# Dense mixture of experts: three of eight experts scaled on ScalarE and summed on TensorE

## The diff under test

Per tile, ScalarE copies experts 0 to 2 from PSUM, each scaled by its column of `SEL`, into a ring of four tiles in SBUF (`GY`). TensorE sums these three into the bank of the bias, by matmuls with the identity as weights that accumulate onto the bias matmul (`bias_and_scaled`). It does this for tile n-3 behind the expert matmuls of tile n, and for the last three tiles at the end. VectorE adds experts 3 to 7 in a new order: 4, 5, 6, 7, and then 3, which waits for ScalarE's reads of the same bank. ScalarE's copies of the transposed gates are split in two pairs, behind its first and its second tile.

```diff
--- before.py
+++ after.py
@@ -40,6 +40,7 @@
 SHIFT_LEAD = 6
 FP = 4
 MASKED = -1e30
+ON_ACT = 3
 
 
 def attention_units():
@@ -180,6 +181,7 @@
         T8 = DEN[0:E, :]
         T8B = PR[0:3 * E, 6:8, :].rearrange("p a c -> p (a c)").bitcast(BF16)
         YT = PR[:, 4:6, :]
+        GY = PR[:, 4:7, :].rearrange("p a t -> p (a t)").rearrange("p (r e d) -> p r e d", r=4, e=ON_ACT)
 
         ident = sb("ident", [P, P])
         identb = sb("identb", [P, P], BF16)
@@ -709,6 +711,21 @@
                 gates(k, Wg1, 0)
                 transpose_x(k, 1)
                 gates(k, Wg1, 1)
+
+                def bias_and_scaled(n):
+
+                    q = n // 4
+                    dst = bank(2 + q % 2)[:, (n % 4) * P:(n % 4 + 1) * P]
+                    if n == 0:
+                        pe.wait_ge(sm(f"t8{k}"), NCH)
+                    if q >= 2 and n % 4 == 0:
+                        pe.wait_ge(sm(f"xadd{k}"), q - 1)
+                    pe.matmul(dst, T8[:, n * P:(n + 1) * P], ber[:, :], start=True, stop=False)
+                    pe.wait_ge(sm(f"gy{k}"), n + 1)
+                    for e in range(ON_ACT):
+                        mm = pe.matmul(dst, ident[:, :], GY[:, n % 4, e, :], start=False, stop=e == ON_ACT - 1)
+                    mm.then_inc(sm(f"y{k}"), 1)
+
                 for n in range(NT):
                     if n == 1:
                         pe.wait_ge(sm("gsub"), GATED[k])
@@ -720,15 +737,10 @@
                     mm.then_inc(sm(f"ye{k}"), 1)
                     if n == 2:
                         transpose_sel(k)
-                    if n in (4, 5, 8, 12):
-
-                        q = (4, 5, 8, 12).index(n)
-                        pe.wait_ge(sm(f"t8{k}"), NCH)
-                        if q >= 2:
-                            pe.wait_ge(sm(f"xadd{k}"), q - 1)
-                        for m in range(4 * q, 4 * q + 4):
-                            pe.matmul(bank(2 + q % 2)[:, (m % 4) * P:(m % 4 + 1) * P], T8[:, m * P:(m + 1) * P], ber[:, :],
-                                      start=True, stop=True).then_inc(sm(f"y{k}"), 1)
+                    if n >= 3:
+                        bias_and_scaled(n - 3)
+                for n in range(NT - 3, NT):
+                    bias_and_scaled(n)
 
             def keys_values():
 
@@ -927,8 +939,8 @@
                 act.wait_ge(sm("gsub"), GATED[k])
                 act.activation(GE, G, ACT.Exp).then_inc(sm("gexp"), 1)
 
-            def copy_t8(k):
-                for q in range(NCH):
+            def copy_t8(k, chunks):
+                for q in chunks:
                     act.wait_ge(sm(f"t8p{k}"), q + 1)
 
                     act.activation(T8[:, q * CH:(q + 1) * CH], bank(2 + q % 2)[0:E, :], ACT.Copy).then_inc(sm(f"t8{k}"), 1)
@@ -966,7 +978,17 @@
                 copy_xt(k, False, 0)
                 copy_xt(k, False, 1)
                 gate_exp(k)
-                copy_t8(k)
+                for n in range(NT):
+                    act.wait_ge(sm(f"sel{k}"), 1)
+                    act.wait_ge(sm(f"ye{k}"), n + 1)
+                    if n >= 4:
+                        act.wait_ge(sm(f"y{k}"), n - 3)
+                    for e in range(ON_ACT):
+                        ins = act.activation(GY[:, n % 4, e, :], expert_bank(n, 0)[:, e * D:(e + 1) * D], ACT.Copy,
+                                             scale=SEL[:, n, e:e + 1])
+                    ins.then_inc(sm(f"gy{k}"), 1)
+                    if n < 2:
+                        copy_t8(k, (2 * n, 2 * n + 1))
 
             def attention(a, k):
                 units = attention_units()
@@ -1231,16 +1253,21 @@
                 dve.tensor_scalar(SEL[:, :, :], G2, 0.5, None, ALU.mult).then_inc(sm(f"sel{k}"), 1)
                 dve.wait_ge(sm(f"sel{k}"), 1)
 
-                ops = sorted((4 * n + e, n, e) for n in range(NT) for e in range(E))
+                turn = {ON_ACT + (i + E // 2 - ON_ACT) % (E - ON_ACT): i for i in range(E - ON_ACT)}
+                shared = E // 2 - ON_ACT
+                ops = sorted(((E - ON_ACT) * n + 2 * turn[e] + (3 if e < E // 2 else 0), n, e)
+                             for n in range(NT) for e in range(ON_ACT, E))
                 added = {}
                 for _, n, e in ops:
-                    if e == 0:
+                    if turn[e] == 0:
                         dve.wait_ge(sm(f"ye{k}"), n + 1)
                     else:
                         dve.wait_ge(sm("dve_chain"), added[n])
+                    if turn[e] == E - ON_ACT - shared:
+                        dve.wait_ge(sm(f"gy{k}"), n + 1)
                     ins = dve.scalar_tensor_tensor(out=X[:, n, :], in0=expert_bank(n, e // 4)[:, (e % 4) * D:(e % 4 + 1) * D],
                                                    scalar=SEL[:, n, e:e + 1], in1=X[:, n, :], op0=ALU.mult, op1=ALU.add)
-                    if e < E - 1:
+                    if turn[e] < E - ON_ACT - 1:
                         mark(ins)
                         added[n] = chain[0]
                     else:
```

## What the kernel has to compute

```python
x_flat = x.reshape(-1, d)                                  # layernormed x, d = 128
gates = jax.nn.softmax(x_flat @ Wg + bg, axis=-1)          # 8 experts
topk_gates, topk_idx = jax.lax.top_k(gates, 2)
topk_gates = topk_gates / jnp.sum(topk_gates, axis=1, keepdims=True)
expert_out = jnp.einsum('nd,edo->neo', x_flat, We) + be    # We 8 x 128 x 128
selected = jnp.take_along_axis(expert_out, topk_idx[:, :, None], axis=1)
out = jnp.sum(selected * topk_gates[:, :, None], axis=1)
...
x = x + 0.5 * _L1_ffn_ref(_layernorm(x, axis=-1), ...)     # k = 3 and k = 5 in the kernel
```

## Where the time went without the edit

| | value |
|---|---|
| median of 3 runs | 824.03 us (823.51 to 832.5) |
| profiled execution | 820.44 us, span of the trace 818.7 us |
| TensorE busy | 696.7 us (85%) |
| VectorE busy | 630.8 us (77%) |
| ScalarE busy | 406.8 us (50%) |
| GpSimd busy | 136.8 us (17%) |
| expert adds (L1241), VectorE, x256 | 71.3 us busy, mean 345 ns |
| expert matmuls (L718), TensorE, x128 | 67.5 us busy, mean 661 ns |
| 360 to 405 us: TensorE, VectorE, ScalarE busy | 31.09, 43.02, 2.12 us |

### One profiled run, no edit

How to read it: one execution, slowest core, us unless ns; L and a number is a source line. 1 busy time by engine, 2 the same in 40 slices (tenths; PEclk the granted TensorE clock), 3 DMA queues, 4 the chain that set the end, 5 groups by cost and what they waited for, 6 DMA issues and landing times.

```text
span 818.7 us, 11887 instructions
## 1 busy us (share of the span) xinstructions
PE 696.7 (85%) x3787; PEld 281.4 (34%) x3787; DVE 630.8 (77%) x1650; ACT 406.8 (50%) x819; POOL 136.8 (17%) x462
## 2 busy tenths in 40 slices
PE   5885999999999769799372988999999999894995
PEld 4431222223322143454141533334433333132642
DVE  7774988999988366879968989798639898106798
ACT  4722388878888614120150255377787477652100
POOL 1004202120212000000000254122335322211000
PEclk9885599999999969879785599599999999867698
DMA  4123032210000000000007420132310000000001
GB/s 133 36 48 96 20 86 72 55 33 10 15 15 14 12 3 1 12 1 0 0 1 181 102 75 14 47 79 48 84 50 18 9 9 8 7 7 7 1 0 52
DMA packets 17344, 29.91 MB, mean 37 GB/s; under 512 B 5097, under 2 KB 13561, under 8 KB 16121
## 3 DMA queue, kind: packets, MB, share of 16 engines
q1 hardware_dynamic: 17186, 29.03, 13.9%
q10 hardware_dynamic: 96, 0.13, 0.1%
HBM read 18.25 MB, written 6.16 MB: 30 GB/s over the span
## 4 chain that ended last, share of the span: by engine, by line
PE 56%; DVE 31%; issue 4%; ACT 4%; DMA 2%; POOL 2%; SPq 0%; ACTq 0%; DVEq 0%; POOLq 0%
PE PS L897 16%; PE PS L847 14%; PE PS L879 14%; DVE X L1241 7%; DVE MX L1352 6%; ACT PR L995 3%; PE PS L770 2%; DVE XD L1391 2%; DVE st L1074 2%; PE PS L850 1%; PE PS L718 1%; DVE XN L1084 1%; PE PS L570 1%; DVE X L1213 1%; PE PS L859 1%
## 5 line engine op out<-in xcount | busy, mean ns | idle before, releaser
L1352 DVE TENSOR_REDUCE MX<-PS 128x1 f32<-128x512 f32 (+3 forms) x560 | 340.8, 668 | 76.4 <-PE PS L850 39.1
L995 ACT ACTIVATE PR<-PS 128x512 f32<-128x512 f32 (+3 forms) x640 | 300.0, 539 | 119.6 <-PE PS L879 116.6
L847 PE MATMUL PS<-KSB,QSA 72*128 72x512 bf16 (+3 forms) x640 | 226.2, 384 | 21.1 <-issue 8.3
L879 PE MATMUL PS<-QSA,KSB 75*128 75x512 bf16 (+3 forms) x640 | 217.6, 367 | 6.4 <-ACT PR L995 5.0
L897 PE MATMUL PS<-PR,V 128*16 128x512 f32 (+3 forms) x1280 | 157.7, 561 | 3.3 <-ACT PR L995 1.3
L879 PEld LDWEIGHTS PS<-QSA,KSB 75*128 75x128 bf16 x640 | 60.3, 100 | 188.2 <-ACT PR L995 137.3
L547 POOL TENSOR_SCALAR_AFFINE_SELECT PR<-PR 128x128 f32<-128x128 f32 x256 | 74.4, 302 | 169.0 <-ACT PR L995 164.6
L847 PEld LDWEIGHTS PS<-KSB,QSA 72*128 72x128 bf16 x640 | 66.1, 104 | 84.6 <-DVE MX L1352 35.3
L1241 DVE SCALAR_TENSOR_TENSOR X<-PS,SEL,X 128x128 f32<-128x128 f32 x256 | 71.3, 345 | 3.1 <-PE PS L718 1.4
L718 PE MATMUL PS<-We,XD 128*128 128x512 f32 x128 | 67.5, 661 | 3.7 <-DVE X L1241 3.7
L924 ACT ACTIVATE XD<-PS 128x512 f32<-128x512 f32 x24 | 17.7, 765 | 98.8 <-PE PS L564 96.5
(11 more groups left out here) (185 smaller groups left out, 562.8 us busy)
## 6 DMA issues: line engine op xcount, KB each, us to landing
QSA<-scr_q SPq DMA_DIRECT2D x18, 384.0 KB
KSB<-scr_k SPq DMA_DIRECT2D x12, 384.0 KB
XD<-OG SPq DMA_DIRECT2D x124, 32.0 KB
scr_q<-XD SPq DMA_DIRECT2D x24, 128.0 KB, 2.4
QSA<-scr_q SPq DMA_DIRECT2D x12, 192.0 KB
scr_k<-XN SPq DMA_DIRECT2D x12, 128.0 KB, 2.4
KSB<-scr_k SPq DMA_DIRECT2D x6, 192.0 KB
X<-in_L_attn_queries SPq DMA_DIRECT2D x2, 512.0 KB, 3.8
```

The source lines that it names most:

```text
L847: mm = pe.matmul(dst[:, o:o + w], QS[0:SHIFT_ROW, 2 * b + c, 4 * g + i, s0:s0 + P], KSof(b, t0)[0:SHIFT_ROW, 4 * g + i, tl:tl + w], start= ...
L879: pe.matmul(score_bank(n)[:, 0:CH - off], KSof(b, tt * P)[0:ROWS, 4 * g + i, tl:tl + P], QS[0:ROWS, 2 * b + c, 4 * g + i, off:CH], start=T ...
L995: act.activation(PR[:, n % NSLOT, off:CH], score_bank(n)[:, 0:CH - off], ACT.Exp)\
L1352: dve.tensor_reduce(MX[:, u % 2, t0 // CH, st, i0:i0 + nh], bank(m % 4)[:, 0:nh * w].rearrange("p (i t) -> p i t", i=nh), AX, ALU.max)\
```

## A guess before measuring

TensorE was to bound the mixtures at 3.00 us a tile: from 362.1, adding 39.0, 3.2 and 0.8 gives 405.1 against 398.63, +6.5 us. Twice that is +13, about 1 back: 824.0 + 12 = 836 us, range 828 to 845.

## Measured

Slower: a run takes 1.6% more time than it did.

The changed kernel takes 839.04 us (median of 4 runs, 837.8 to 846.36), against 823.77 us (4 runs, 822.89 to 832.5) for the kernel before: ratio 1.0163, 95% interval 1.0096 to 1.0229. The other 36 times of the kernel before in the later runs lie in two groups about 9 us apart (820.6 to 824.8 and 829.1 to 832.7 us), but for two between them (826.5 and 828.4 us).

A forecast was written before the change was run, and what follows sets the result against it.

The forecast's parts named there:

- VectorE is the limit before, at 2.47 us a tile: Dense mixtures before the change: VectorE sets the time, 39.5 us for 16 tiles; three adds fewer leave about 1.6 us a tile.
- Exactly the new amount of TensorE's work: TensorE in the mixtures: two expert and four small matmuls recur after 3.00 us before, so a changed tile takes 3.00 us.
- the strongest way to the other side: Mixtures: accumulating small passes cost a quarter of 0.43 us, 2.56 us a tile, time stays 824 us; within 1%: 0.18.
- TensorE won't wait for VectorE: Mixtures: tile n's last add comes about 0.7 us after tile n+3's matmuls; TensorE spends 1.1 us on small ones.
- ScalarE is no limit: Mixtures: ScalarE's three added PSUM reads, 282 ns each, take under 0.9 us a tile.
- The start: Mixture's start: the fourth tile's matmuls begin near 362.1, after the gate transposes and about nine adds; first add at 359.12.
- The end: Mixture's end: three tiles' small matmuls are left on TensorE, 3 x 1.08 = 3.2 us.
- thirteen tiles: Middle of a mixture: 13 tiles x 3.00 = 39.0 us, reaching 401.1.
- the last chunk add: Mixture's end on VectorE: 0.8 us, ending at 405.1 against 398.63 before.
- About 1 us back from the clock: After a mixture: TensorE's shorter pause before the next stage's transposes may keep its clock higher, returning about 1 us.
- the 12 us forecast: Whole kernel: +13 us from two mixtures, about 1 us back; 824.0 + 12 = 836 us.

## Looking back

### Why the prediction was right, and where two steps missed

The main cause: in a dense mixture the change moves the limit from VectorE, 2.47 us a tile, to TensorE, 3.00 us a tile, by three fp32 identity matmuls. With these left out, or with the three copies and the identity in bf16, the pitch fell to 2.69 us and a mixture from 46.65 to 40.95 and 40.94 us; with VectorE's order changed so that banks come free earlier it stayed at 3.00 us.

1. *VectorE is the limit before, at 2.47 us a tile.* Right: VectorE was busy 43.02 of the 45 us from 360 us on, and in the first mixture it waited for TensorE once, 0.7 us. The mean record of an add is 345 ns, but 28 of them took 8.09 us, 0.289 us apart, and only the pitch gives the length of the stage.
2. *Exactly the new amount of TensorE's work stood already in the trace before: two expert matmuls and four small ones in 3.00 us.* Right to the hundredth, though partly by luck: two differences cancelled. The four bias matmuls in a row had taken 1.08 us and the expert matmuls behind them 1.92; one bias and three identity matmuls take 0.41 + 0.78 = 1.19 and the expert matmuls 1.81. The small matmuls aren't a quarter of a large one: a pass (one of the two records of an fp32 matmul) of 512 columns takes 0.43 us, one of 128 columns 0.135 to 0.205. So the strongest way to the other side, 2.56 us a tile and no change of time, didn't come.
3. *TensorE won't wait for VectorE, and ScalarE is no limit.* Right: in 363 to 408 us TensorE waited for VectorE once, 0.4 us, while VectorE waited 17.8 us for the expert matmuls. The prediction puts tile n's last add about two adds after the matmuls of tile n+3, which themselves wait for it; it comes two adds after those of tile n+2. VectorE's turn began at 376.88 us, so by its pitch two adds were done near 377.5 us, and TensorE's next expert matmuls began at 377.96, about 0.5 us later. ScalarE's three copies take 0.88 us a tile.

```profile
376.88 1.13 DVE L1268 SCALAR_TENSOR_TENSOR X<-PS,SEL,X 128x128 f32<-128x128 f32 x4 [1.48 <-PE PS L735]
```

4. *The start.* The fourth tile's matmuls began 2.86 us after the first add; 3.0 was forecast.
5. *The end: three tiles' small matmuls at 1.08 us each.* This term was mis-sized. Alone, with nothing behind them, the four small matmuls of a tile take 1.28 us (405.03 to 406.31), so the tail was 0.6 us longer a mixture. With it the sum is 2.86 + 39.16 + 3 x 1.28 + 0.79 = 46.65 us: the start, thirteen tiles (365.87 to 405.03), the small matmuls of three tiles, and the last chunk add, which had been put at 0.8. The mixtures lost 2 x 7.15 = 14.3 us, not 13.
6. *About 1 us back from the clock.* This didn't hold to the end. TensorE's pause behind the first mixture fell from 12.9 to 8.1 us, and the clock then rose earlier. At the same distance from the mixture's end, before and after the change:

```profile
412.00:416.00 4.00, 4.00 (x9) 2.12 (x8) 1.57 (x7) 1.87 (x7) 0.00 (x0) 0.60 0.00 0
...
423.00:427.00 4.00, 4.00 (x11) 2.23 (x10) 2.09 (x9) 2.60 (x10) 0.00 (x0) 0.81 0.00 0
```

The third number from the end is the granted clock: 0.60 before, 0.81 after. The statistics behind the projections (`BATCH_NORM_AGGREGATE`) started 19.22 us after the mixture's end, against 20.06 before, so 0.8 us had come back; that the shorter pause did it isn't shown. By the second mixture the gain was gone: from the first mixture's end to the second's first add it took 378.12 us, after 377.48. Of six variants of the changed kernel, with the same work there, five took 376.54 to 377.99 us and one 385.56 us, so a term of 1 us can't be told from the spread of single executions.

So instead of the 12 us forecast the median moved by 15.3: 14.3 us from the mixtures, and 1 us that the traces don't place and that is less than the interval of the ratio leaves open (0.96% to 2.29%, 8 to 19 us). The two profiled executions differ by 3.9 us ahead of the first mixture (its first add comes at 359.12 us before and 363.01 us after). In the six variants, whose work up to there is that of the changed kernel, it comes at 359.52 to 362.50 us. So executions of the same work differ by 3 us there; nothing ties the 3.9 us to the change, and nothing rules out a small part of it.

What the prediction left unsaid is how little the relief of VectorE could be worth. Even with the three matmuls gone a mixture takes 40.95 us, 1.4 us more than before the change, since expert 3's add, behind the first add of tile n+2, closes a loop over the three pairs of PSUM banks: two adds, the expert matmuls, the next add, 2.69 us around, more than VectorE's 2.47 us of before. With one expert on ScalarE the pitch was 2.69 us again, and the kernel took 828.78 us. Only with both limits taken away, the sum in bf16 and the adds in the order of the tiles, did the pitch reach 2.46 us, a mixture 37.18 us and the kernel 818.07 us, 0.9888 of the time before (0.9832 to 0.9944); that form rounds three experts' shares to bf16, the mixture gains 0.6 us from the earlier start of the fourth tile, and its two mixtures explain 4.7 us of the gain.

On the size of the passes: an fp32 matmul of 512 columns shows as two records 0.43 us apart, 0.86 us in all, while in attention bf16 matmuls of 512 columns start 0.22 us apart, so one fp32 matmul takes the time of about four in bf16. TensorE in attention, before the change:

```profile
200.28 0.38 PE L847 MATMUL PS<-KSB,QSA 72*128 72x512 bf16 x1
200.50 0.38 PE L879 MATMUL PS<-QSA,KSB 75*128 75x512 bf16 x1
```

The Trainium skill, "FP8 and Floating Point Precision", section "TensorE Precision Notes", counts 4 passes through the array for true fp32. The trace agrees in time, 0.86 / 0.22 = 3.9, though it shows two records and not four.

A bias matmul has 8 rows of weights and an identity matmul 128, both 128 columns, and still the first could stand for the second: their weight loads have medians of 182 and 192 ns in the changed kernel. The Trainium skill, "TensorE: Matmul & The Clock Gate", section "LDWEIGHTS (loading the stationary operand)", says that a load goes by the columns and not by the rows; the trace agrees within 10 ns.

### What to carry to other kernels

Before moving work off the busiest engine, add up per tile what the receiving engine will do, from pitches in the same stage, not from its share of busy time. Here TensorE had, before the change, four expert passes of 0.43 us and a bias matmul of 0.27 us in a tile of 2.47 us. That is 2.0 us of work and, by this estimate, 0.5 us to spare, and the tile came to 3.00 us, 1.0 us more than its work had been. The busy share misleads both ways. From 375 to 398 us TensorE was busy 17.43 of 23 us, which looks like room, but its last expert matmuls end near 393 us; from 363 to 391 us it was busy 27.21 of 28 us, since records overlap:

```profile
363.00:391.00 28.00, 27.21 (x80) 11.76 (x78) 26.86 (x98) 0.00 (x0) 0.00 (x0) 1.00 0.00 1
```

Small fp32 matmuls with the identity are a dear way to add. Each expert moved cost TensorE 0.23 to 0.29 us a tile (3.00 to 2.77 us with one fewer, six passes in 0.87 us for three), as much as the 0.289 us that VectorE's add had cost. Then look for the loop behind the limit: a ring of buffers whose last reader is moved later can cost as much as the work that was taken away. With three adds fewer on VectorE and no identity matmul at all, the tile took 2.69 us, more than the 2.47 us of before.

### What the runs showed of the hardware

- The same fp32 pass of 128 columns costs different amounts by its neighbours: 0.135 us in a run of eight bias passes (1.08 us), 0.205 us as a pair of bias passes ahead of identity passes (0.41 us), 0.145 us as one of the six identity passes (0.87 us, 405.44 to 406.31).
- Of six identity passes two taken away save 0.23 us a tile (3.00 to 2.77 us), less than 2 x 0.145; three bf16 matmuls in place of the six passes leave 0.18 us of 0.78 (382.59 to 382.77 us, with the sum in bf16 and the adds in the order of the tiles).
- Adds to the same tile, each waiting for the one before, run 0.39 us apart: five take 1.90 us, and the record of one is 0.35 us. Where two tiles alternate they run 0.289 us apart (28 in 8.09 us). The row is from the adds in the order of the tiles, with the fp32 sum:

```profile
381.72 1.90 DVE L1267 SCALAR_TENSOR_TENSOR X<-PS,SEL,X 128x128 f32<-128x128 f32 x5 [0.42 <-PE PS L735]
```

- TensorE's clock can sit at its lower level in a busy stretch: in one execution, with two experts on ScalarE, it was 0.50 from 660 to 680 us with TensorE busy 20.00 of 20 us (from 650 to 660 us it had been busy 8.80 of 10 us), where the seven other traces have 1.00. That execution took 7.4 to 9.0 us more between the mixtures than the others. The times of the kernel before fall in groups as far apart, but none of its long executions was traced, so whether this is their cause isn't shown.
